# Moving 20 rounded weight pieces beside the first gate product, and making the joint weight first in the down phase

### What is the reference?

```python
def _weight_quant(w):   # one scale for the whole matrix, then -1, 0 or 1
    scale = 1.0 / jnp.clip(jnp.mean(jnp.abs(w)), 1e-05)
    return jnp.clip(jnp.round(w * scale), -1.0, 1.0) / scale
def _act_quant(x):      # one scale per row
    scale = 127.0 / jnp.clip(jnp.max(jnp.abs(x), axis=-1, keepdims=True), 1e-05)
    return jnp.clip(jnp.round(x * scale), -128.0, 127.0) / scale
def _bitlinear(x, w):
    return jnp.einsum('bsi,oi->bso', _act_quant(x), _weight_quant(w))
...
xn = _layernorm(x, axis=-1)                     # x: 16 x 2048 x 1024
query, key_, value = xn @ Wq, xn @ Wk, xn @ Wv  # 1024 x 1024 each
global_query = sum over s of query * softmax(query * SCALE, axis=-1)
p = global_query[:, None, :] * key_
global_key = sum over s of p * softmax(p * SCALE, axis=-1)
attn = query + (global_key[:, None, :] * value) @ Wr
gate = jax.nn.silu(_bitlinear(xn, w_gate))      # inner size 4096
up = _bitlinear(xn, w_up)
return x + attn + _bitlinear(gate * up, w_down)
```

### Which lines change?

Of the 64 gate and up pieces only the first 44 are rounded in the key pass. The first two tiles are no longer worked with gate and up side by side: all of their gate is made first, 16 blocks of 8 matmuls, and the other 20 up pieces are read into a ring of their own (eight buffers, of which four come free halfway through the key pass and four at its end) and rounded beside it; their up follows. Of the next two tiles nothing changes in the product. The differences of the gate blocks for the Strassen product are made on GpSimd in place of VectorE. The sums over the down weight start with 8 pieces beside the up of the first two tiles and take 12 pieces in each of the next two.

Wv and the first copy of Wr are read and turned to bf16 by ScalarE beside the later gate/up pairs. The first joint weight is made at the very start of the down phase, the second ahead of the seventh pair, and each tile's attention product runs with its own pair from the first on. The turned hidden rows of tiles 0 to 2 are asked for beside the last gate/up pairs, and all seven down weight blocks are loaded back after the last up. Several buffers move to make room.

```diff
+KR = 44
...
-        if t < 15:
-            return 7 + ((t - 8) * 10) // 6
-        return 17 + ((t - 14) * 47 + 16) // 17
+        return 7 + ((t - 8) * (KR - 7) + 22) // 23
...
+            def up_piece(i):
+                if i >= 8:
+                    e.wait_ge(M["tern"], KR + i - 7)
+                elif i in (0, 4):
+                    e.wait_ge(M["k"], (NTB, NT)[i // 4])
+                e.dma_start(out=uring[i % 8], in_=piece_src(("rndu", KR - 32 + i))).then_inc(
+                    M["u_ld%d" % (i % 8)], 16)
...
+            for a in range(16):           # ScalarE
+                jj, t = divmod(a, 2)
+                e.wait_ge(M["ga"], a + 1)
+                silu(t, jj, half(P01, t), h_sb[t][:, jj * 512:(jj + 1) * 512], col(cgu, 2 * t))
+                if a < 64 - KR:
+                    round_piece(KR + a)
+                if a in (4, 10):
+                    rows_up(2 + a // 10)
...
+            for a in range(16):           # VectorE
+                if a < 64 - KR:
+                    ternary(KR + a)
...
+            def alone(a, gate):           # TensorE
+                jj, t = divmod(a, 2)
+                if gate and jj == 0:
+                    e.wait_ge(M["xiT%d" % t], 16)
+                if t == 0 and jj % 2 == 0:
+                    e.wait_ge(M["tern"], 4 * jj + (8 if gate else 40))
+                if a >= 2:
+                    e.wait_ge(M["g" if gate else "h"], a - 1)
+                elif not gate:
+                    e.wait_ge(M["p_w2"], NT)
+                for k in range(8):
...
+                    inst = e.matmul(half(P01 if gate else P23, t), blk(xset[0], 8 * t + k),
+                                    w[:, c:c + 512], start=(k == 0), stop=(k == 7))
+                inst.then_inc(M["ga" if gate else "gu"], 1)
+            for a in range(16):
+                alone(a, True)
+                if a == 1:
+                    key_column(1)
+            for a in range(16):
+                alone(a, False)
+            for t in range(2, ND):
                 for jj in range(8):
                     gate_up(t, jj)
...
+                if p == NP - 2:           # SyncE, beside gate/up
+                    for t in range(3):
+                        hidden_load(t)
             e.wait_ge(M["up"], NUP)
-            for b in range(3, 7):
+            for b in range(4):
                 wd_load(b)
-            hidden_load(2)
+            x_rest(0)
+            x_rest(1)
+            wd_load(4)
+            wd_load(5)
             hidden_load(3)
             for c in range(4):
                 for t, cc in quantised_beside(NP, c):
                     hq_store(t, cc)
-            for t in range(4):
-                turn_xn(t)
...
+            wd_load(6)
+            turn_xn(0)
+            turn_xn(1)
...
+                    if 0 <= n - VFIRST < 16:    # ScalarE, beside gate/up
+                        kind, k = VALUE[n - VFIRST]
+                        if kind == "wv":
+                            value_in(k)
+                        else:
+                            value_out(k)
...
+            joint_load(2)                 # ScalarE, after the last gate/up pair
+            joint_load(3)
             whole = [key for c in range(4) for key in quantised_beside(NP, c)]
+            for key in whole[0:4]:
+                hidden_up(*key)
+            for i in range(4):
+                joint_load(4 + i)
+                hidden_up(*whole[4 + i])
...
+            for m in range(8):            # VectorE
+                joint_out(0, m)
+                if 1 <= m < 5:
+                    for t, cc in quantised_beside(NP, m - 1):
+                        hidden_whole(t, cc)
...
+            joint(0)                      # TensorE
             for p in range(NP):
                 e22, e21, a11, a22, a21, a12 = parts_of(p)
-                if p == 4:
+                if p == 6:
                     joint(1)
...
-                if p == 1:
-                    joint(0)
-                    for t in range(4):
-                        mix(t, 0)
-                        mix(t, 1)
```

More of the change, by code:

```diff
@@ L286, in quantised_beside @@
         return [(t, c) for t in range(first, 2 * p)]
-    pieces = [(t - 1, c) for t in range(1, ND) for c in range(4)]
+    pieces = [(t, c) for t in range(ND - 1) for c in range(4)]
     for p in range(FPAIR, NP + 1):
@@ L303, in mixes_of @@
         return [("M", 2 * p + j // 2, j % 2) for j in range(4)]
-    added = parts_of(0) + parts_of(1) + mixes_of(0) + mixes_of(1)
-    for p in range(2, NP):
+    added = []
+    for p in range(NP):
         a, m = parts_of(p), mixes_of(p)
@@ L428, in sync_prog @@
             turn_xi(1)
-            pieces_through(rounded(63))
-            for j in range(4):
+            pieces_through(rounded(KR - 1))
+            for i in range(8):
+                up_piece(i)
+            x_again(4)
+            x_again(5)
+            for a in range(16):
+                if a + 8 < 64 - KR:
+                    up_piece(a + 8)
+                if a in (6, 12):
+                    turn_xi(2 + a // 12)
+            x_again(6)
+            x_again(7)
+            for i in range(16, 64 - KR - 8):
+                up_piece(i + 8)
+            for j in range(12):
                 down_piece(j)
-            for t in range(ND):
-                x_again(t + 4)
+            for t in (2, 3):
                 for jj in range(8):
-                    down_piece(8 * t + jj + 4)
-                    if t and 2 <= jj < 6:
-                        hq_store(t - 1, jj - 2)
+                    for j in range(down_sums(t, jj), down_sums(t, jj + 1)):
+                        if j + 4 < 36:
+                            down_piece(j + 4)
+                    if t == 2 and jj >= 2:
+                        hq_store(*pieces[jj - 2])
+                    if t == 3 and jj in (0, 1):
+                        hq_store(*pieces[6 + jj])
+                    if t == 3 and jj >= 2 and jj < 6:
+                        hq_store(*pieces[6 + jj])
                     if jj == 5:
@@ L470, in sync_prog @@
                     hq_store(t, cc)
-            for t in range(4):
-                turn_xn(t)
-            for p in range(2, NP):
-                hidden_load(2 * p)
-                hidden_load(2 * p + 1)
+            wd_load(6)
+            turn_xn(0)
+            turn_xn(1)
+            for p in range(1, NP):
+                if p >= 2:
+                    hidden_load(2 * p)
+                    hidden_load(2 * p + 1)
                 for t in (2 * p, 2 * p + 1):
@@ L497, in gpsimd_prog, with gate_block @@
                                 ALU.mult).then_inc(M["cv_wk"], 1)
+            def gate_block(n, out, a, b):
+                c = slice(n * D, (n + 1) * D)
+                e.tensor_tensor(out[:, c], a[:, c], b[:, c], ALU.subtract,
+                                saturate=False).then_inc(M["gT"], 1)
+            e.wait_ge(M["k_sum"], NT)
+            e.wait_ge(M["tern"], 32)
+            for n in range(8):
+                gate_block(n, gT1, gB12, gB11)
+            for n in range(8):
+                gate_block(n, gT3, gB22, gB12)
+            e.wait_ge(M["tern"], 64)
+            e.wait_ge(M["gT"], 8)
+            for n in range(8):
+                gate_block(n, gT2, gB22, gT1)
+            for n in range(8):
+                e.wait_ge(M["gT"], 17 + n)
+                gate_block(n, gnT4, gB21, gT2)
             for k in range(16):
@@ L748, in hidden_whole @@
                 e.tensor_copy(hq[n % 4], hq[n % 4].bitcast(I16)).then_inc(M["hq"], 1)
-            for t in range(ND):
+            for a in range(16):
+                if a < 64 - KR:
+                    ternary(KR + a)
+                if a == 1:
+                    key_total(1)
+                for t in (2, 3):
+                    if a == 6 * t - 11:
+                        rows_normal(t)
+                    if a == 6 * t - 10:
+                        rows_max(t)
+                        rows_scale(t)
+                    if a == 6 * t - 7:
+                        rows_whole(t)
+            for a in range(16):
+                jj, t = divmod(a, 2)
+                if a + 16 < 64 - KR:
+                    ternary(KR + a + 16)
+                hidden(t, jj, half(P23, t), h_sb[t][:, jj * 512:(jj + 1) * 512])
+                if jj >= 4:
+                    hidden_max(t, jj - 4)
+            hidden_scale(0)
+            hidden_scale(1)
+            for t in range(2, ND):
                 for jj in range(8):
-                    n = 8 * t + jj
                     hidden(t, jj, half(P23, jj % 2), g_sb[jj % 2])
[L754 to L757, removed]
+                    if t == 2 and jj:
+                        hidden_whole(*pieces[jj - 1])
+                    if t == 3 and jj < 5:
+                        hidden_whole(*pieces[7 + jj])
                     if jj == 1:
@@ L878, in add_mix, with joint_out @@
                     e.wait_ge(M["ya"], EARLIER[("M", t, i)])
-                xr = half(xring[t % 4], i)
```

(45 more changed lines are left out.)

314 lines of the change are left out of this document (136 added, 178 removed).

### What does the profiler show before the change?

One profiled execution on the slowest core, in us unless ns is written; L12 is line 12 of the kernel. 1 busy time (PEld: TensorE's weight loads), 2 busy tenths in 40 slices (PEclk: granted clock), 3 DMA queues, 4 the chain that ended last, 5 costly groups with the idle time before them and its releaser, 6 DMA issues.

```text
span 1848.6 us, 25923 instructions; the slowest of 8 cores (1806.3 to 1848.6 us)
## 1 busy us (share of the span) xinstructions
PE 1693.1 (92%) x7878; PEld 764.0 (41%) x7878; DVE 1146.2 (62%) x1743; ACT 841.9 (46%) x1230; POOL 108.0 (6%) x85
## 2 busy tenths in 40 slices
PE   4988877699899999999999999975499999999999
PEld 2444333244344444444444444432143444444444
DVE  6998677778677778777776767633133444444443
ACT  3878767756556666666656555523102000000000
POOL 0031030000011011111100000000000000000000
PEclk9999999899999999999999999997799999999999
DMA  9998898657434444444232262179869555757671
GB/s 301 312 271 282 235 311 264 232 154 228 149 107 132 114 134 131 128 136 120 90 80 69 76 170 52 45 212 192 147 169 230 145 131 129 184 117 185 122 186 52
DMA packets 305529, 301.60 MB, mean 163 GB/s; under 512 B 208240, under 2 KB 255344, under 8 KB 304496
## 3 DMA queue, kind: packets, MB, share of 16 engines
q1 hardware_dynamic: 290416, 245.41, 50.6%
q10 hardware_dynamic: 14976, 54.53, 9.1%
HBM read 191.89 MB, written 57.67 MB: 135 GB/s over the span
## 4 chain that ended last, share of the span: by engine, by line
PE 71%; DVE 9%; DMA 8%; issue 5%; SPq 4%; ACT 2%; DVEq 0%; ACTq 0%
PE P L1352 21%; PE P L1334 18%; PE P L1394 17%; PE P L1433 5%; SPq L402 3%; PE P L1413 3%; PE P L1317 3%; PE P L1320 3%; DMA wring<-wgT 3%; DVE qneg L544 2%; DVE bnst L526 2%; DMA h<-hq_s 2%; DVE xn L534 1%; DMA wring<-wq 1%; DVE pneg L558 1%
## 5 line engine op out<-in xcount | busy, mean ns | idle before, releaser
L1352 PE MATMUL P<-wu,xset 128*128 128x512 fp8e4 x1792 | 424.3, 380 | 0.0
L1095 ACT COPY P<-P 128x512 f32<-128x512 f32 x216 | 123.8, 573 | 658.4 <-PE P L1394 496.9
L1394 PE MATMUL P<-wdb,h 128*128 128x512 fp8e4 x1280 | 292.7, 385 | 23.4 <-DVE h L850 16.1
L725 DVE SCALAR_TENSOR_TENSOR h_sb<-P,cgu,g_sb 128x512 f32<-128x512 f32 x256 | 186.9, 748 | 177.6 <-ACT g_sb L1057 151.3
L1352 PEld LDWEIGHTS P<-wu,xset 128*128 128x128 f16 x1792 | 175.6, 98 | 212.5 <-issue 1.9
L1334 PE MATMUL P<-gT,xset 128*128 128x512 fp8e4 x896 | 221.7, 380 | 0.0
L1394 PEld LDWEIGHTS P<-wdb,h 128*128 128x128 f16 x1280 | 126.4, 99 | 180.1 <-issue 33.6
L1334 PE MATMUL P<-wg,xset 128*128 128x512 fp8e4 x672 | 173.3, 380 | 0.0
L1071 ACT ACTIVATE hq<-h_sb,hsc 128x1024 int16<-128x1024 f32 x128 | 146.2, 1146 | 26.9 <-DMA hq_s<-hq 22.7
L732 DVE TENSOR_REDUCE hm<-h_sb 128x1 f32<-128x1024 f32 x128 | 150.7, 1214 | 6.2
L871 DVE SCALAR_TENSOR_TENSOR xring<-P,cdv,xring 128x512 f32<-128x512 f32 x96 | 70.1, 747 | 115.8 <-PE P L1394 86.3
(11 more groups left out here) (94 smaller groups left out, 1770.4 us busy)
## 6 DMA issues: line engine op xcount, KB each, us to landing
wring<-wgT SPq DMA_DIRECT2D x64, 512.0 KB, 15.2
wring<-wuT SPq DMA_DIRECT2D x64, 512.0 KB, 6.8
xring<-x SPq DMA_DIRECT2D x64, 512.0 KB, 4.8
dring<-wdT SPq DMA_DIRECT2D x64, 512.0 KB, 3.9
hq_s<-hq SPq DMA_DIRECT2D x128, 256.0 KB, 2.4
xring<-x ACTq DMA_DIRECT2D x32, 512.0 KB, 9.5
y<-xring ACTq DMA_DIRECT2D x32, 512.0 KB, 4.8
wring<-wk SPq DMA_DIRECT2D x16, 512.0 KB, 9.6
```

What stands on the lines that cost most here:

```text
L725: e.scalar_tensor_tensor(h_sb[t % 2][:, jj * 512:(jj + 1) * 512], bank, col(cgu, 2 * t + 1), g, ALU.mult, ALU.mult).then_inc(M["h"], 1)
L1095: e.copy(out, bank).then_inc(M[event], 1)
L1352: inst = e.matmul(side[n % 3], blk(rows_of, k), wu8[:, k * I + jj * 512:k * I + (jj + 1) * 512], start=(k == 0), stop=(k == 7))
L1394: inst = e.matmul(bank, blk(hpart(p, part), k), half(wdb[b], k), start=(k == 0 and not seeded), stop=(k == 15), skip_group_check=True)
```

### How fast was the old version?

| quantity | value |
|---|---|
| median of 3 runs | 1837.04 us (1835.47 to 1842.37) |
| profiled execution, its own time | 1850.42 us |
| span of its slowest core, which the profile shows | 1848.6 us (cores 1806.3 to 1848.6) |
| TensorE matmul (PE) busy | 1693.1 us, 92% |
| VectorE (DVE) busy | 1146.2 us, 62% |
| ScalarE (ACT) busy | 841.9 us, 46% |
| GpSimd (POOL) busy | 108.0 us, 6% |
| moved by DMA | 301.60 MB, 163 GB/s on average |

### What was expected?

TensorE was taken to bound the kernel, with the change touching two places where it idles. Terms: 14 - 10 + 43 = 47 us off 1837 us; predicted 1790 us, range 1766 to 1815 us.

### What happened to the run time?

The kernel now needs 1.5% less time.

The changed kernel takes 1813.84 us (median of 5 runs, 1811.32 us the fastest), the kernel before 1842.36 us in the same comparison: a ratio of 0.9854, 95% interval 0.9824 to 0.9884. One of the changed kernel's five runs took 1992.49 us, at a lower granted clock (0.87 to 0.89) on four of the cores, and the ratios and intervals of this document leave such runs out. The changed kernel is faster by 1.5%; 2.6% were forecast. The profiled execution took 1813.84 us.

What follows compares the result with a forecast made beforehand.

Steps and rivals of the forecast that it cites:

- The key pass: Key pass, paced by VectorE's chain: twenty rounded up pieces fewer, 0.68 us each, take off about 14 us.
- The gate product alone: First gate product, 16 blocks: ScalarE's SiLU and rounding and the pieces' arrival cost some 2.3 us each, 10 us lost.
- where those engines have room: Work moved elsewhere, GpSimd's differences and ScalarE's conversions, was claimed to fall where those engines have room; no size given.
- The start of the down phase: Down phase start, 1240 to 1360 us: TensorE loses 63 us before; 20 us of stall kept, 43 us won.
- The 20 us kept: Down phase start: stall left because ScalarE issues the joint weight's last loads behind hidden stores, themselves behind a turned load.
- The 63 us: TensorE's loss at the down phase start before the change, as turned rows and Wv, Wr come late.
- The joint product as filler: Down phase start: 28 us of joint product, ready from operands made earlier, runs while weights and rows arrive.

### Why was the prediction right about the sign and too high about the gain?

The kernel takes 1813.84 us, a ratio of 0.9854 (0.9824 to 0.9884); 47 us less were forecast, 28.5 us were measured in the medians. The time lies just inside the stated range, whose upper end was 1815 us. **The main cause of the gain is that 8 MB of reads and 16 conversions to bf16, those of Wv and Wr, left the start of the down phase.** With these put back, in a kernel whose joint weight is made behind six parts of the first pair, the time from the last up product to the end was 607.9 us, against 574.4 us without putting them back, and the whole gain was gone: ratio 1.0036 (1.0003 to 1.007). The kernel before takes 608.3 us there, the changed one 578.2. Reads and conversions were put back together; in that run ScalarE was occupied with the conversions for 26.9 us, of which 4.7 us were waits for transfers, and TensorE waited 33.1 us for them. In the kernel before the waits for transfers were longer, 14.3 us in the conversions of Wr alone, so how the gain divides between the two is not shown.

Point by point, in medians of the cores:

- *The key pass: twenty roundings of 0.68 us less, 14 us.* Right in kind and nearly in size: it ends 11.0 us sooner. In its last 17 tiles the saving is 13 us (98.1 us before on the slowest core, 84.8 after). In the six tiles before them it is slower: 33.0 to 36.1 us before and 35.6 to 41.0 after on the eight cores. There pieces come too late in both kernels (on the slowest cores ScalarE waits 10.6 us for them from 225 to 275 us before, 12.8 after). The new schedule asks for up to one piece more by then; that this is the reason was not tried.
- *The gate product alone: 2.3 us a block, 10 us given back.* The term was mis-sized, 18.7 us by the stage, and its reason was wrong. I had it from ScalarE and the arrival of the pieces; what sets most of it is VectorE beside GpSimd. The step that failed is the sentence that GpSimd's differences fall "where those engines have room". GpSimd had room; VectorE beside it had not: its rounding took 2.00 us in place of 0.68. With the differences cut to an eighth the gate product took 32.6 us in place of 44.7, for 27 us of matmuls at the full rate, and the stretch to the first Strassen part 11.2 us less. With the differences whole and the roundings back in the key pass the gate product took 32.1 us, so it takes both of them side by side. With the differences only started later the gate product took 32.3 us, but they then stopped a VectorE copy for 31 us and the kernel was no faster than the one before (1.0004, 0.9968 to 1.004). The Trainium skill, "SBUF — State Buffer", section "Who interferes with whom", says that VectorE and GpSimd share one pair of ports and that VectorE's copies, casts and tensor_scalar in their two-port modes and GpSimd's operations shut each other out, the one that came second waiting for the whole instruction; by that rule the roundings are slowed, and the trace agrees (2.00 against 0.68 us). The copy's 31 us go beyond one instruction: they span a run of 16. Reductions and the products read from PSUM took the same beside GpSimd as without it (1.22 and 0.75 us).
- *So the first half of the change is a loss.* 11.0 us won, 18.7 us lost. With all pieces rounded in the key pass again the kernel took the same (ratio 0.987, 0.985 to 0.9889): the pieces go from a stretch paced by VectorE to another one that VectorE paces while GpSimd runs.
- *The start of the down phase: 63 us lost before, 20 us kept, 43 us won.* The 20 us kept were right: TensorE stood still for 18.7 us in the first joint product (the product that makes the joint weight), and for the reason given, the joint weight's last loads on ScalarE behind the stores of the last hidden rows. With ScalarE's loads and VectorE's sums put ahead of those, and the first turned rows ahead of the last four stores, the first down product came 32.6 us after the last up product in place of 52.3, and the kernel's ratio was 0.9771 (0.9732 to 0.981). What I had wrong is what holds the stores: not the turned load as such. With it moved behind them they stood 27.0 us behind the weight blocks, and only 3.3 us were won.
- *The 63 us.* This is the largest miss: 43 us forecast, 30.1 us measured. The term was mis-sized for a typical core, since I read it from the slowest one, in an execution of 1850.42 us where the median was 1837.04. On that core the two waits behind Wv and Wr were 30.0 us, on the others 14.6 to 27.3 us. The slowest cores' stage shrank by 51.0 us, more than the 43, but the median core had 21 us less to lose (608.3 against 629.2 us). After the change the spans of the cores differ by 14 us in place of 42.
- *The joint product as filler.* "The change puts 28 us of joint product here, ready from operands made earlier": the second half of the sentence is the gain, the first is not. With the joint product behind six parts of the first pair the stage took 574.4 us, no more than the 578.2 with it first. Nor does the third tile's earlier turned load matter: with the fourth tile's load moved behind the stores the stage took 574.9 us, and with the third tile's moved there too 574.4 us.

Summed over the stages' medians this is -11.0 + 18.7 - 30.1 = -22.4 us, against -14 + 10 - 43 = -47; of the 24.6 us between them 12.9 lie in the down phase, 8.7 in the gate stretch and 3.0 in the key pass. The median span itself fell by 18.5 us. For the slowest cores of the two traces the sum is -7.0 + 22.4 - 51.0 = -35.6, which is their difference in span (36.3) but for 0.7 us. So a part of what the metric gained is that the cores end closer together.

That ScalarE's loads of Wq get through while SyncE's queue stands is in a trace as well. With the loads put ahead of the stores, ScalarE asked for the last three pieces from 1239.44 us on and VectorE added them from 1253.25 us on, while one turned load held SyncE's queue from 1234.92 to 1267.23 us. The Trainium skill, "DMA: Bandwidth & Descriptors", section "Queues, rings and completion order", says that each transfer engine goes round the queues that have work, a packet at a time; the trace fits that.

Left open: the remaining 7.5 us of the longer stretch between the key pass and the Strassen parts, which stays without GpSimd's differences, was not taken apart.

### What carries over to other kernels?

Before work is moved to an engine that has room, look at which engine it will run beside, and with which operations: ask whether the operations there keep their duration. Where one engine's program waits for a store, look at what stands behind that wait in the same program; putting independent loads ahead of it (13.7 us less in the down phase) was worth more than reordering the queue itself (3.3 us). And read a gap on all cores before it is priced, since the slowest core of one trace shows the largest, 629 us here where the median core had 608.

### What did the runs show of the hardware?

- A VectorE copy can stay blocked over a whole run of GpSimd operations, not only for one of them: 30.98 us beside 16 differences of 2.0 us each, on seven of eight cores. On the eighth, and in the first run of 16 in the changed kernel, the two engines took turns (up to 2.5 us for an operation of VectorE). What decides between the two was not found.
- Taking turns costs GpSimd too: in the changed kernel 2.36 us for a difference beside VectorE's roundings, 2.01 us without them.
- One turned load held SyncE's queue for 24.0 to 27.2 us on the eight cores, behind six weight blocks of 1 MB; loads issued on ScalarE's queue meanwhile landed meanwhile.
